# Score operands in two row halves, and the split of the row maxima on GpSimd

**Profile.** The page is one execution under the profiler, slowest core; times in us unless marked ns, Lnnn a source line. Parts: engine busy times, 40 slices in busy tenths (PEclk is TensorE's granted clock), DMA queues, the critical chain, the costliest instruction groups (busy, mean ns, idle before and its releaser), DMA issues.

```text
span 380.9 us, 7088 instructions
## 1 busy us (share of the span) xinstructions
PE 349.3 (92%) x2504; PEld 169.9 (45%) x2504; DVE 280.1 (74%) x627; ACT 191.1 (50%) x249; POOL 70.6 (19%) x73
## 2 busy tenths in 40 slices
PE   7967995889999999999999999997999979999795
PEld 3534663333343443443443443442225447658483
DVE  4673793989878778788788778889533167978884
ACT  1581343446656657567666666663345652133131
POOL 3200121795000000000000000397500001120300
PEclk9896998699999999999999999997558999999899
DMA  9898939002201202202202202200000000000001
GB/s 301 117 362 220 315 64 200 4 5 48 54 7 47 53 5 46 52 5 48 50 5 51 47 5 52 47 7 0 9 0 5 2 2 0 1 2 0 2 0 55
DMA packets 18172, 21.86 MB, mean 57 GB/s; under 512 B 1670, under 2 KB 16906, under 8 KB 17742
## 3 DMA queue, kind: packets, MB, share of 16 engines
q1 hardware_dynamic: 17736, 19.50, 21.1%
q0 software_dynamic: 416, 2.10, 2.6%
HBM read 11.89 MB, written 6.82 MB: 49 GB/s over the span
## 4 chain that ended last, share of the span: by engine, by line
PE 66%; DVE 17%; DMA 7%; ACT 4%; issue 4%; POOL 1%; SPq 0%; POOLq 0%; DVEq 0%; ACTq 0%
PE ps L1025 16%; PE ps L1001 16%; PE ps L1011 14%; DMA stk<-mrow 3%; DVE mneg L597 3%; PE ps L956 2%; PE ps L1035 2%; PE ps L1013 2%; PE ps L1003 2%; DVE kv L539 2%; DMA qk_gq<-parts 2%; PE ps L1157 2%; PE ps L1098 2%; DMA x_sb<-x 1%; DVE x_sb L717 1%
## 5 line engine op out<-in xcount | busy, mean ns | idle before, releaser
L597 DVE TENSOR_REDUCE mneg<-ps 128x1 f32<-128x512 f32 x256 | 173.7, 685 | 55.6 <-PE ps L1003 31.5
L428 ACT ACTIVATE parts<-ps 128x1024 f32<-128x1024 f32 x128 | 131.0, 1024 | 97.4 <-PE ps L1013 56.8
L1001 PE MATMUL ps<-stk 76*128 76x512 bf16 x256 | 102.7, 401 | 13.8 <-DVE mneg L597 6.6
L1011 PE MATMUL ps<-stk 76*128 76x512 bf16 x256 | 86.4, 405 | 4.1 <-DMA stk<-mrow 4.1
L1025 PE MATMUL ps<-parts,vb 128*32 128x256 f32 x1024 | 87.1, 410 | 1.1 <-ACT oev L419 0.6
L1001 PEld LDWEIGHTS ps<-stk 76*128 76x128 bf16 x256 | 25.5, 100 | 78.5 <-DVE mneg L597 35.4
L1011 PEld LDWEIGHTS ps<-stk 76*128 76x128 bf16 x256 | 25.1, 102 | 31.9 <-issue 7.0
L1025 PEld LDWEIGHTS ps<-parts,vb 128*32 128x32 f32 x1024 | 21.8, 110 | 39.4 <-issue 36.2
L292 POOL COPY vb<-vc 128x128 f32 (+1 forms) x16 | 4.7, 303 | 173.8 <-PE ps L1025 147.8
L1013 PE MATMUL ps<-cb 128*128 128x128 bf16 x128 | 29.8, 233 | 0.0
L1003 PE MATMUL ps<-cb 128*128 128x128 bf16 x128 | 28.9, 225 | 0.0
(11 more groups left out here) (157 smaller groups left out, 387.2 us busy)
## 6 DMA issues: line engine op xcount, KB each, us to landing
kv<-kv POOLq DMA_DIRECT2D x2, 1016.0 KB, 8.9
stk<-qk_gk SPq DMA_DIRECT2D x8, 192.0 KB
stk<-qk_gq SPq DMA_DIRECT2D x8, 192.0 KB
stk<-qk_sk SPq DMA_DIRECT2D x8, 192.0 KB
stk<-qk_sq SPq DMA_DIRECT2D x8, 192.0 KB
wc<-pk_c SPq DMA_DIRECT2D x1, 1024.0 KB, 16.8
qk_gk<-parts SPq DMA_DIRECT2D x2, 384.0 KB, 5.4
qk_gq<-parts SPq DMA_DIRECT2D x2, 384.0 KB, 5.2
```

The lines of the kernel that those rows point to most:

```text
L428: act.activation(a_buf[:, kt % 2, 2 * p:2 * p + 2, :], ps[:, 2 + 2 * p:4 + 2 * p, :], ACT.Exp) \
L597: dve.tensor_reduce(mneg[:, par, r:r + 1], bank(r % 2), AX.X, ALU.max, negate=True) \
L1001: ins = pe.matmul(dst, stk[:, u, 1, h, P * q:P * (q + 1)], stk[:, u, 0, h, :], start=True, stop=u % 2 == 1)
L1011: ins = pe.matmul(dst, stk[:, u, 0, h, P * kt:P * (kt + 1)], stk[:, u, 1, h, :], start=True, stop=u % 2 == 1)
```

**Old kernel.**

| what | value |
|---|---|
| time, median of 3 runs | 386.14 us (383.32 to 394.44) |
| the profiled execution's own time | 382.83 us |
| span of the profiled execution | 380.9 us |
| mean granted clock of TensorE | 0.932 |
| PE busy | 349.3 us (92%) |
| DVE busy | 280.1 us (74%) |
| ACT busy | 191.1 us (50%) |
| POOL busy | 70.6 us (19%) |
| chain of waits, by engine | PE 66%, DVE 17%, DMA 7%, ACT 4%, issue 4% |

**Task.**

```python
def _mha(x, wq, wk, wv, wo, bias):
    scores = jnp.einsum('bqhd,bkhd->bhqk', q, k) / np.sqrt(dh) + bias
    a = jax.nn.softmax(scores, axis=-1)
    return jnp.einsum('bhqk,bkhd->bqhd', a, v).reshape(b, s, dm) @ wo
nx = _ln(x, ln1_g, ln1_b) * (1 + sc_m[:, None, :]) + sh_m[:, None, :]
o1 = _mha(nx, grid_wq, grid_wk, grid_wv, grid_wo, gb)   # 512 x 512 scores, -distance
o2 = _mha(nx, reg_wq, reg_wk, reg_wv, reg_wo, rb)       # local: |i - j| <= 1
o3 = _mha(nx, ent_wq, ent_wk, ent_wv, ent_wo, eb)       # local: pairs
o4 = _mha(nx, sem_wq, sem_wk, sem_wv, sem_wo, sb)       # 512 x 512 scores, no bias
gate = jax.nn.softmax(jnp.concatenate([o1, o2, o3, o4], -1) @ fus_wg + fus_bg, -1)
x = x + g_m[:, None, :] * ((gate[..., 0:1] * o1 + ...) @ fus_wo)
x = x + g_f[:, None, :] * (silu(nx2 @ ffn_w1) * (nx2 @ ffn_w3) @ ffn_w2)
...                                                      # then the second layer
```

**Modification.** The operand of the scores gets 63 rows for a head (48 data, 12 bias, 3 for the maxima), even heads in rows 0 to 62, odd heads in rows 64 to 126, and the products are issued alternating between the halves. The order of the 16 score tiles changes accordingly, the diagonal products follow behind the pairs, loads and the copies of the maxima are split by half (four copies of the maxima a step in place of one). The split of the row maxima leaves DVE and is done by POOL; the products and sums of the local attention, done by POOL in one block before, are spread over the first eight steps, and the reciprocals of the local sums move to later places on DVE. The diff is cut where names and constants follow from this.

```diff
--- before
+++ after
@@ -22,10 +22,12 @@
 SCALE = 1.0 / DH ** 0.5
 TERMS = 6
 DATA = TERMS * DH
-MROW = 64
+HALF = 64
+BROW = DATA + 12
+KROWS = BROW + 3
+PAIRS = G // 2
 OUTS = 16 * 2 * 3
-LOADS = 16 * (2 + 1)
-ROWS = MROW + 3 * G
+LOADS = 16 * 2 * 2
 STEPS = 2 * B * NG
 VW = 32
 WARM = 20
...
@@ -60,7 +62,7 @@
         wc = sb("wc", [P, W_END])
         rw = sb("rw", [P, R_END])
         cb = sb("cb", [P, 2 * P], BF16)
-        stk = sb("stk", [ROWS, 4, 2, G, S], BF16)
+        stk = sb("stk", [P, 4, 2, PAIRS, S], BF16)
         nxb = sb("nx", [P, B, S])
         nxs = sb("nxs", [P, B, S])
         vc = sb("vc", [P, 2, B * NG, QT, G * DH])
@@ -73,7 +75,7 @@
         oev = sb("oev", [P, S])
         mneg = sb("mneg", [P, 2, G * QT])
         mres = sb("mres", [P, 2, G * QT])
-        mprt = sb("mprt", [P, 2, QT, 3, G], BF16)
+        mprt = sb("mprt", [P, 2, QT, G, 3], BF16)
         mrow = sb("mrow", [G * 3, 2, S], BF16)
         orec = sb("orec", [P, QT * G])
         mv = sb("mv", [P, 4, NT, 2])
@@ -182,8 +184,8 @@
             sp.dma_start(rw[:, :], rows).then_inc(sm["rw_in"], 16)
             sp.dma_start(wb[:, 512:1536], pk_b[:, 512:1536]).then_inc(sm["wb_in"], 16)
             stk_r = stk[:, :, :, :, :].rearrange("r a b c d -> r (a b c d)")
-            sp.dma_start(stk_r[DATA:MROW, :], stk_c).then_inc(sm["cst_in"], 16)
-            sp.dma_start(stk_r[MROW:ROWS, :], stk_o).then_inc(sm["cst_in"], 16)
+            for e in range(2):
+                sp.dma_start(stk_r[HALF * e + DATA:HALF * e + KROWS, :], stk_c).then_inc(sm["cst_in"], 16)
             sp.dma_start(cb[:, :], cst_bf).then_inc(sm["cst_in"], 16)
             sp.dma_start(wc[:, 0:W_W1], pk_c[:, 0:W_W1]).then_inc(sm["wo_in"], 16)
             sp.dma_start(wc[:, W_W1:W_END], pk_c[:, W_W1:W_END]).then_inc(sm["wc_in"], 16)
@@ -204,17 +206,19 @@
             def load(u, bg):
 
                 for side in range(2):
-                    src = qk_dram[u % 2][side].rearrange("n h d j q -> n (d j) h q")
-                    sp.dma_start(stk[0:DATA, u, side, :, :], src[bass.ds(bg, 1)].rearrange("o r h q -> (o r) h q")) \
-                        .then_inc(load_done[u], 16)
-                sp.dma_start(stk[MROW:ROWS, u, 1, :, :].rearrange("r h q -> r (h q)"), stk_o[:, G * S:2 * G * S]) \
-                    .then_inc(load_done[u], 16)
+                    src = qk_dram[u % 2][side].rearrange("n (p e) d j q -> n e (d j) p q", e=2)
+                    for e in range(2):
+                        sp.dma_start(stk[HALF * e:HALF * e + DATA, u, side, :, :],
+                                     src[bass.ds(bg, 1), e].rearrange("o r p q -> (o r) p q")).then_inc(load_done[u], 16)
 
             def max_rows(step, u):
 
                 sp.wait_ge(sm["mt_evac"], step + 1)
-                sp.dma_start(stk[MROW:ROWS, u, 1, :, :],
-                             mrow[:, u % 2, :].unsqueeze(1).broadcast_to([3 * G, G, S])).then_inc(m_done[u], 16)
+                for e in range(2):
+                    for p in range(PAIRS):
+                        h = 2 * p + e
+                        sp.dma_start(stk[HALF * e + BROW:HALF * e + KROWS, u, 1, p, :], mrow[3 * h:3 * h + 3, u % 2, :]) \
+                            .then_inc(m_done[u], 16)
 
             for i in range(3):
                 parts_out(i)
@@ -287,49 +291,80 @@
                                      (kv[edge:edge + 1, slot, :, end], kv[edge:edge + 1, 1, :, end])):
                         gp.dma_start(dst, src).then_inc(sm["kv_moved"], 16)
 
-            def spread_v(u, bg):
-
-                gp.tensor_copy(vb[:, u, :, :, 0:DH].rearrange("p k h (o c) -> p o k h c", o=1),
-                               vc[:, u % 2, bass.ds(bg, 1)].rearrange("p o k (h c) -> p o k h c", h=G)) \
-                    .then_inc(v_done[u], 1)
-
+            def spread_v(step):
+
+                gp.tensor_copy(vb[:, step % 4, :, :, 0:DH], vc[:, step % 2, step // 2].rearrange("p k (h c) -> p k h c", h=G)) \
+                    .then_inc(v_done[step % 4], 1)
+
+            def split(step):
+
+                par = step % 2
+                m = mneg[:, par, :].rearrange("p (h q) -> p q h", h=G)
+                rest = mres[:, par, :].rearrange("p (h q) -> p q h", h=G)
+                gp.wait_ge(sm["s_max"], 16 * (step + 1))
+                if step >= 2:
+                    gp.wait_ge(sm["mt_ready"], step - 1)
+                link(gp.tensor_copy(mprt[:, par, :, :, 0], m))
+                link(gp.tensor_tensor(rest, m, mprt[:, par, :, :, 0], ALU.subtract))
+                link(gp.tensor_copy(mprt[:, par, :, :, 1], rest))
+                link(gp.tensor_tensor(rest, rest, mprt[:, par, :, :, 1], ALU.subtract))
+                gp.tensor_copy(mprt[:, par, :, :, 2], rest).then_inc(sm["m_split"], 1)
+
+            def loc_product(n):
+                link(gp.tensor_tensor(pv[:, n], kv[:, n, 0], ql[:, 0 if n < 3 else 1], ALU.mult))
+
+            def loc_sum(n):
+                g = pv[:, n].rearrange("p t (h d) -> p (t h) d", d=DH)
+                link(gp.tensor_tensor(g[:, :, 0:4], g[:, :, 0:4], g[:, :, 4:8], ALU.add))
+                link(gp.tensor_tensor(g[:, :, 0:2], g[:, :, 0:2], g[:, :, 2:4], ALU.add))
+                link(gp.tensor_tensor(l5[:, n, :].unsqueeze(2), g[:, :, 0:1], g[:, :, 1:2], ALU.add))
+
+            def loc_mask():
+                lr = ls[:, 0:3 * NT * H].rearrange("p (n h) -> p n h", h=H)
+                gp.tensor_tensor(lr, lr, lmask.unsqueeze(2).broadcast_to([P, 3 * NT, H]), ALU.add).then_inc(sm["loc_scores"], 1)
+
+            split(0)
             gp.wait_ge(sm["ones_set"], 1)
             gp.wait_ge(sm["tok_act"], 2 * NT)
-            for u in range(4):
-                spread_v(u, u // 2)
-
-
+            for step in range(4):
+                spread_v(step)
             neighbours()
+            split(1)
             gp.wait_ge(sm["tok_act"], 4 * NT)
+            loc_product(1)
+            loc_product(3)
+            loc_product(4)
             gp.wait_ge(sm["kv_moved"], 16 * 6)
-            for n in range(5):
-                ins = gp.tensor_tensor(pv[:, n], kv[:, n, 0], ql[:, 0 if n < 3 else 1], ALU.mult)
-            link(ins)
-            pg = prod[:, :].rearrange("p (g d) -> p g d", d=DH)
-            link(gp.tensor_tensor(pg[:, :, 0:4], pg[:, :, 0:4], pg[:, :, 4:8], ALU.add))
-            link(gp.tensor_tensor(pg[:, :, 0:2], pg[:, :, 0:2], pg[:, :, 2:4], ALU.add))
-            link(gp.tensor_tensor(ls[:, :].unsqueeze(2), pg[:, :, 0:1], pg[:, :, 1:2], ALU.add))
-
-            lr = ls[:, 0:3 * NT * H].rearrange("p (n h) -> p n h", h=H)
-            gp.tensor_tensor(lr, lr, lmask.unsqueeze(2).broadcast_to([P, 3 * NT, H]), ALU.add).then_inc(sm["loc_scores"], 1)
-
-            with gp.Fori(0, LOOPED) as it:
-                for u in range(4):
-                    gp.wait_ge(sm["a_free"], 2 + 4 * (4 * it + u + 1))
-                    spread_v(u, 2 * (it + 1) + u // 2)
+            for step in range(12):
+                if step < 2:
+                    loc_product(2 * step)
+                elif step < 7:
+                    loc_sum(step - 2)
+                elif step == 7:
+                    loc_mask()
+                gp.wait_ge(sm["a_free"], 2 + 4 * (step + 1))
+                spread_v(step + 4)
+                split(step + 2)
             gp.wait_ge(sm["loc_max"], 1)
             gp.tensor_tensor(l5[:, 0:3, :], l5[:, 0:3, :], lsm[:, 0:1, :].broadcast_to([P, 3, NT * H]), ALU.subtract)
             gp.tensor_tensor(l5[:, 3:5, :], l5[:, 3:5, :], lsm[:, 1:2, :].broadcast_to([P, 2, NT * H]), ALU.subtract) \
                 .then_inc(sm["loc_soft"], 1)
+            split(14)
             gp.wait_ge(sm["loc_exp"], 1)
             link(gp.tensor_tensor(lsm[:, :, :], l5[:, 0:4:3, :], l5[:, 1:5:3, :], ALU.add))
             gp.tensor_tensor(lsm[:, 0, :], lsm[:, 0, :], l5[:, 2, :], ALU.add).then_inc(sm["loc_sum"], 1)
 
-            for n in range(5):
+            def loc_weight(n):
                 w = ls[:, n * NT * H:(n + 1) * NT * H].unsqueeze(2).broadcast_to([P, NT * H, DH])
-                ins = gp.tensor_tensor(pv[:, n].rearrange("p t (h d) -> p (t h) d", d=DH),
-                                       kv[:, n, 1].rearrange("p t (h d) -> p (t h) d", d=DH), w, ALU.mult)
-            link(ins)
+                link(gp.tensor_tensor(pv[:, n].rearrange("p t (h d) -> p (t h) d", d=DH),
+                                      kv[:, n, 1].rearrange("p t (h d) -> p (t h) d", d=DH), w, ALU.mult))
+
+            loc_weight(0)
+            loc_weight(1)
+            loc_weight(2)
+            split(15)
+            loc_weight(3)
+            loc_weight(4)
             link(gp.tensor_tensor(pv[:, 0], pv[:, 0], pv[:, 1], ALU.add))
             gp.tensor_tensor(o_loc[:, 0], pv[:, 0], pv[:, 2], ALU.add)
             link(gp.tensor_tensor(o_loc[:, 1], pv[:, 3], pv[:, 4], ALU.add))
@@ -594,27 +629,9 @@
             def row_max(step, r, par):
 
                 dve.wait_ge(sm["s_ready"], 16 * step + r + 1)
```

(152 more changed lines are left out.)

**Outcome.** Change in run time: +4.3%.

The changed kernel takes 401.44 us (median of 4 runs, 399.54 to 402.80). Against runs of the kernel before on the same chip the ratio is 1.043, with a 95% interval of 1.033 to 1.053: slower by 4.3%, where 363 us had been forecast. The profiled execution has a span of 401.0 us against 380.9. In some executions of any of these kernels the half clock (1.2 GHz) lasts tens of microseconds longer, and such runs count in the medians of this document but not in its ratios.

What follows compares the result with a forecast made beforehand. TensorE was taken to set the 13.96 us step before, VectorE to limit the changed one at about 12 us, taken as 12.7. Terms: 17 + 8 + 9 - 11 = 23 us less, from 386 to 363 us, range 347 to 382.

Steps and rivals of the forecast that it cites:

- 17 us less in the 14 steps: Steady steps: 12.7 us each in place of 13.96 us, 14 x 1.25 = 17 us less.
- 8 and 9 us less where GpSimd works beside VectorE: Split off VectorE during Pool's local attention: some 8 us less before the loop, about 9 us in steps 12 and 13.
- 11 us more at the end: Step 14: Pool waits for the last maxima before its remaining weightings, so TensorE stands still about 11 us.
- I take 12.7 us a step: Steady steps: VectorE's about 12 us, with maxima returning through four small copies on the path, taken as 12.7 us.
- a floor of 12 us from VectorE: Steady steps: VectorE's maxima, 0.5 us of reading back and gaps give about 12 us, limiting the saving.
- The rival of the forecast: Loop: waiting TensorE granted 1.2 GHz for about six steps, 7 us more each, end about 405 us; slower given 0.09.
- The two products on different row halves: Score products: neighbours on different halves may run at once, saving up to 3.4 us a step; without overlap near 378 us.

**Why the prediction was wrong.**

The forecast was 363 us (347 to 382), 23 us less than before; it came out at 401.4 us, 4.3% slower (interval 3.3 to 5.3%). Its sum was 17 us less in the 14 steps, 8 and 9 us less where GpSimd works beside VectorE, and 11 us more at the end.

**The main cause.** The row halves bring the row maxima of a step back through four small copies in place of one, and TensorE came to wait for them at the fourth key tile of every step: 1.6 us in the odd steps and 1.0 us in the even ones, where the kernel before had stood 0.4 us once and then at most 0.2 us, in odd steps alone. From the evacuation of the maxima to the first product behind the wait it took 3.97 us, with three issues of 0.69, 0.65 and 0.64 us one after the other and 1.7 us from the start of the fourth to the landing, against 2.7 us with one copy. Behind each of the 1.6 us waits, so once in two steps, TensorE ran at 1.2 GHz for some 3 us (granted clock 0.57 in the next 3.4 us). Two steps took 30.75 us in place of 28.1 us. When TensorE waited at that place only for the two copies that its next two products need, behind one product more and with the copies ordered for it, the waits in the loop and the dips of the clock were gone, two steps took 27.3 us, and the kernel went from 401.4 us to 378.8 us with its four copies a step. Of these 3.45 us the clock is the smaller part: with the row halves alone (400.3 us) two steps took 29.75 us where it stayed full behind nearly the same waits and 31.2 us where it fell once, 1.4 us more. The kernel before with nothing but four copies in place of one took 469 to 501 us, 23% more by its shorter runs, but that size is the half clock, which held there for 158 us in which TensorE never stood; the one step at full clock took 15.3 us in place of 13.45, with a wait of 2.07 us.

By the Trainium skill, "DMA: Bandwidth & Descriptors", section "Anatomy of one DMA", the fixed cost of a transfer issued from GpSimd is about 2 us and mostly completion, and issue adds little. The single copy of the kernel before, on SP's queue, is near that: 2.5 us, of which 0.83 us were issue. With four copies the issues of 0.65 us on that queue are what adds up.

**The step that failed.** "I take 12.7 us a step", where a step took 14.0 us before, stood for a floor of 12 us from VectorE and whatever the copies add, 0.7 us at most. Steps measured 15.0 us (odd) and 15.75 us (even), where the kernel before had 13.45 and 14.7. Over the eleven steps 1 to 11 that is 29 us more than forecast, which is most of the 38 us between forecast and result. The copies were named as being on the path but their price was worked out from no row, though the trace before had TensorE standing at that point in the odd steps, for the copy or for a maximum that ended about with it, and a copy issue of 0.83 us in view. A wait already at its limit takes all that is added: 1.3 us more on the path of the maxima became 1.4 us more of standing in an odd step. The clock behind such a wait was not in that term.

The rival of the forecast, about 405 us, came near the result by luck. It had TensorE at 1.2 GHz for about six steps, 7 us more in each; in the changed kernel the clock fell for some 3 us at a time, seven times in 14 steps, an estimate of 10 us in all at the 1.4 us that one such fall cost with the row halves alone.

Two smaller terms failed besides. The floor of 12 us was said to come from VectorE: with every wait repaired the steps take 11.9 and 13.9 us, 12.9 us in the mean, but TensorE is busy for 11.6 and 13.9 us of them and VectorE for 10.5 us, so the forecast number is nearly reached and its reason is not. And the start, which had no term, took 7.5 us more.

**What held.** The two products on different row halves do start together (0.01 us apart), and with the waits gone a kernel with halves needs 12.1 and 15.2 us for its steps, one with all heads on the same rows 13.7 and 16.2 us at the same full clock. Freeing VectorE of the split counted where GpSimd does the local attention: steps 12 and 13 fell by 9.3 us (9 forecast), step 0 by 3.8 us, half of the 8 us forecast. In the trace before, split operations took 1.8 us beside a running product on GpSimd against 0.17 us without, and the row maxima 0.68 us either way. By the Trainium skill, "SBUF — State Buffer", section "Who interferes with whom", a cast in a two-port mode or an operation with two SBUF inputs can be blocked by one on GpSimd while a reduction is not. The trace agrees. The wait for the local output at the end was forecast at 11 us and measured 12.6 us.

**What was missed besides.**
- The order of the diagonals. VectorE could not begin a maximum of a grid step until the next score product, which itself waited for VectorE, had been made. Putting the diagonal earlier changed nothing on the changed kernel (401.3 us) and is worth 10.8 us once the other repairs are in (358.8 against 348.0 us). It cost nothing only while a larger wait covered it.
- The start. The first product with V came at 75.6 us in place of 68.1 us, although the first scores began 3.3 us earlier. A score product between products on all rows costs 0.95 us a unit against 0.65 us. The Trainium skill, "TensorEngine Tiling (Array Packing)", section "Key Properties", says that a change of tiling mode drains the array. The 0.30 us fit that, though no row shows a drain by itself. Issuing the scores two and two ahead of the loop, with half as many such changes, took back 3.4 us of the kernel's time. The four copies of step 0, issued at 59.4 us while the large transfers ran, took 12.6 us to land where the one copy took 8.0 us; that part was not tested by itself.

**The parts.** The split on GpSimd alone gives 382.1 us (ratio 0.998), the row halves alone 400.3 us (1.044). The first wins 3.5 us in step 0 and 11 us in steps 12 and 13, and loses 12.8 us to its own order of work; with the last two splits behind the local attention it gives 366.0 us (0.957). With all repairs (the wait by pair, the earlier diagonal, the scores two and two at the start, and the last two splits behind the local attention) the whole change gives 348.0 us (0.908). So the idea of the forecast was sound and the kernel as changed was not: 53 us lay in the waits, the clock behind them and the order of work.

**What to carry to other kernels.**

Before splitting one transfer into several, look whether the consumer already waits for it: then every added issue on the queue is paid once a step, and it may suffice to let the consumer wait only for the part that it needs first. Price a wait of TensorE and the clock behind it apart, from stretches at either clock in the same trace, and do not read the price of a wait from a run in which the half clock held: there TensorE may not have waited at all. And test a repair again when a larger wait has gone: a change that gives nothing may be hidden, not useless.

**What the runs showed of the hardware that was not expected.**

- In the changed kernel a wait of 1.6 us (1.3 us the last time), once in two steps, was followed by a granted clock of 0.56 to 0.58 in the next 3.4 us, all seven times; the waits of 1.0 us between them were followed by full clock each time. With the row halves alone, waits of 1.5 us were followed by full clock three times in a row (at 140.6, 170.4 and 200.1 us) and by a fall to 0.61 and 0.56 the next two times. What decides it stays open.
- The half clock can hold on while TensorE is hardly ever idle: 0.50 over 158 us, all of them busy, in the kernel before with four copies, 0.52 over 117 us with 111.3 us busy in the kernel with all heads on the same rows. Both came back to full clock later in the same execution. What made it stay so long, and why the same kernel varied from 445 to 572 us, stays open.
- Issues of small copies on SP's queue took 0.64 to 0.69 us each, for 3 KB, hardly less than the 0.83 us of the one copy of 48 KB.
- A score product on 60 rows in one half, between token products on all rows, took 0.95 us with its token product, one on 76 rows 0.65 us, both at full clock.
